# A decoder on one core: VectorE's mask for the second half of the scores goes ahead of the residual and the groups' work

### Which function is being tuned?

```python
x = _layernorm(x + L0_attn(x))                # A: causal self-attention, 16 heads of 8, and a linear part
x = _layernorm(x + L0_xattn(x, ctx, mask0))   # B: cross attention to 120 tokens
x = _layernorm(x + L0_ffn(x))                 # C: 8 experts, the gates of the best two
x = _layernorm(x + L1_attn(x))                # D: "agent" attention over a group of 4 sequences
x = _layernorm(x + L1_xattn(x, ctx, mask1))   # E: cross attention
x = _layernorm(x + L1_ffn(x))                 # F: fp8 product
# in A, B and E, for every head:
scores = q @ k.T / sqrt(8) + mask
weights = softmax(scores)
out = (weights @ v) @ Wo
```

### What was edited?

VectorE's step makes the second half of the masked scores right after the experts' products that stand before it; the residual (`back_res`), the carried values (`back_vp`) and part of the groups' work, gathered in a new function `misc_late`, follow behind it. Within `misc_late` are the normalization of C, the scale and the units of the fp8 conversion, and the statistics and normalization of F. The normalization of C is thus later in its step, and the first four agent products go one place on in the schedule.

```diff
-                             ((y + 1, 1), ("agent", 1, n)), ((y + 1, 2), ("agent", 2, n)),
-                             ((y + 2, 0), ("agent", 3, n)), ((y + 2, 1), ("agent", 4, n)),
+                             ((y + 1, 2), ("agent", 1, n)), ((y + 2, 0), ("agent", 2, n)),
+                             ((y + 2, 1), ("agent", 3, n)), ((y + 2, 2), ("agent", 4, n)),
...
-                    if (t, place) == (Y[n] + 1, 0): group_norm("C", n, acc[:, n % 2], xc)
...
-                    if (t, place) == (W[n] + 1, 0): fp8_scale(n)
-                    if (t, place) == (W[n] + 2, 0): fp8_units(n)
-                    if (t, place) == (W[n] + 5, 0): group_stats("F", n, facc)
-                    if (t, place) == (W[n] + 6, 0):
+
+            def misc_late(t):
+
+                for n in range(NG):
+                    if t == Y[n] + 1: group_norm("C", n, acc[:, n % 2], xc)
+                    if t == W[n] + 1: fp8_scale(n)
+                    if t == W[n] + 2: fp8_units(n)
+                    if t == W[n] + 5: group_stats("F", n, facc)
+                    if t == W[n] + 6:
                         dve.wait_ge(s_yout_free, 16 * (n + 1))
                         group_norm("F", n, facc, yout)
...
                 misc(t, 0)
                 if f: front_proj(f)
-                if v and not first: back_res(v)
-                if last: back_res(c)
-                if first: back_vp(v)
                 expert_weigh(rest, 2)
                 expert_hidden(alone, 3)
                 expert_hidden(joined, 0)
                 if g: scores(g, 1)
+                if v and not first: back_res(v)
+                if last: back_res(c)
+                if first: back_vp(v)
+                misc_late(t)
                 misc_product(t, 1)
                 misc(t, 1)
```

### What did one profiled run look like?

One profiled execution on the slowest core, in us unless ns is written; L12 is line 12 of the kernel. 1 busy time (PEld: TensorE's weight loads), 2 busy tenths in 40 slices (PEclk: granted clock), 3 DMA queues, 4 the chain that ended last, 5 costly groups with the idle time before them and its releaser, 6 DMA issues. The chain is left out here.

```text
span 1466.4 us, 36128 instructions
## 1 busy us (share of the span) xinstructions
PE 1272.2 (87%) x13710; PEld 869.4 (59%) x13710; DVE 1030.6 (70%) x2536; ACT 770.9 (53%) x1428; POOL 677.7 (46%) x1243
## 2 busy tenths in 40 slices
PE   4777989989999989899899989899888998898773
PEld 2455556657666666566566666566566666566542
DVE  3676676777678777877778787877778767657564
ACT  2445646655665556564665556555665544524242
POOL 4554333455434555445534555445565335435342
PEclk9899989999999999999999999999999999899887
DMA  6100000001000000000000000000000000100000
GB/s 152 48 15 1 23 15 1 23 1 29 2 9 13 12 21 9 9 23 21 1 17 15 8 22 9 9 23 21 2 9 22 8 2 8 28 1 2 22 1 15
DMA packets 43290, 24.65 MB, mean 17 GB/s; under 512 B 23408, under 2 KB 42992, under 8 KB 43120
## 3 DMA queue, kind: packets, MB, share of 16 engines
q1 hardware_dynamic: 40704, 21.43, 5.6%
q10 hardware_dynamic: 2416, 0.91, 0.3%
HBM read 20.24 MB, written 2.10 MB: 15 GB/s over the span
## 5 line engine op out<-in xcount | busy, mean ns | idle before, releaser
L935 ACT ACTIVATE P<-pR 120x512 f32<-120x512 f32 (+1 forms) x384 | 208.4, 594 | 236.3 <-PE pR L605 235.8
L1305 DVE TENSOR_REDUCE smax<-sc 128x8 f32<-128x960 f32 (+1 forms) x192 | 224.8, 1171 | 4.2 <-DVE rt L1420 0.3
L710 PE MATMUL pY<-w,ffn_buf 128*128 128x128 f32 (+1 forms) x1536 | 210.9, 280 | 10.0 <-DVE ffn_buf L1456 9.9
L710 PEld LDWEIGHTS pY<-w,ffn_buf 128*128 128x128 f32 (+1 forms) x1536 | 189.4, 192 | 23.2 <-issue 15.6
L1295 DVE TENSOR_TENSOR sc<-pR,mask 128x480 f32<-128x480 f32 x256 | 155.6, 649 | 67.0 <-PE pR L574 39.0
L1128 POOL TENSOR_TENSOR rstd<-ve,half 128x1 f32<-128x1 f32 x96 | 53.8, 561 | 278.1 <-DVE ve L1380 278.1
L1065 POOL TENSOR_SCALAR split<-qk 128x128 f16<-128x128 f32 (+1 forms) x288 | 89.2, 333 | 158.0 <-ACT vaug L910 105.8
L920 ACT ACTIVATE splitT<-pM 128x1024 f16<-128x1024 f16 x96 | 98.6, 1027 | 74.0 <-PE pM L545 73.9
L1162 POOL TENSOR_TENSOR acc<-acc,ffn_buf 128x512 f32<-128x512 f32 x64 | 81.4, 1272 | 89.4 <-DVE ffn_buf L1456 87.4
L1295 DVE TENSOR_TENSOR sc<-pR,causal 128x512 f32<-128x512 f32 x128 | 82.1, 682 | 57.3 <-PE pR L574 57.3
L1468 DVE TENSOR_TENSOR ffn_buf<-pA,ffn_buf 128x512 f32<-128x512 f32 (+1 forms) x122 | 83.7, 686 | 45.5 <-PE pA L738 25.7
(11 more groups left out here) (265 smaller groups left out, 2881.3 us busy)
## 6 DMA issues: line engine op xcount, KB each, us to landing
mask_twice<-in_mask SPq DMA_DIRECT2D x32, 120.0 KB, 3.0
x0T<-in_xT SPq DMA_DIRECT2D x8, 256.0 KB, 2.9
x<-in_x SPq DMA_DIRECT2D x8, 256.0 KB, 2.9
out<-yout SPq DMA_DIRECT2D x8, 256.0 KB, 2.3
ctxBT<-in_ctxT SPq DMA_DIRECT2D x8, 240.0 KB, 3.5
ctxET<-in_ctxT SPq DMA_DIRECT2D x8, 240.0 KB, 3.3
mask<-in_mask SPq DMA_DIRECT2D x8, 240.0 KB, 2.8
ffn_buf<-in_w SPq DMA_DIRECT2D x1, 1408.0 KB, 7.7
```

The lines of the kernel that those rows point to most:

```text
L710: last = pe.matmul(pY[:, 128 * b:128 * b + 128], Hh[0:m, c % 4, 128 * b:128 * b + 128], w2[0:m, e, q, :], start=(q == 0 and b == 0), stop= ...
L935: act.activation(P[0:mw(st), j, :, :], bank_of("T", k, j)[0:mw(st), :].rearrange("p (g c) -> p g c", g=NQ), ACT.Exp).then_inc(s_exp, 1)
L1305: dve.tensor_reduce(smax[:, u % 2, js, :], sc[:, js, :, 0:mw(st)], AX.X, ALU.max).then_inc(s_max, 1)
```

### What were the times without the change?

| what | value |
|---|---|
| time, median of 3 runs | 1469.04 us (1465.48 to 1469.19) |
| profiled execution: its time, its span | 1468.17 us, 1466.4 us |
| mean granted TensorE clock | 0.960 |
| TensorE matmul (PE) busy | 1272.2 us (87%) |
| VectorE (DVE) busy | 1030.6 us (70%) |
| ScalarE (ACT) busy | 770.9 us (53%) |
| GpSimd (POOL) busy | 677.7 us (46%) |

### What was expected?

TensorE, busy 87% of the span and in order, was taken as the limit, each step starting on GpSimd's split. A 92 us delay less 10 us and 10 us gave 72 us more: 1541 us, range 1492 to 1590 us.

### Did it help?

New time over old: 1.0817, so slower.

| what | before | after |
|---|---|---|
| time, median | 1467.26 us (1458.47 to 1469.19) | 1581.88 us (1580.9 to 1598.73) |
| ratio after to before, with its 95% interval | | 1.0817 (1.0772 to 1.0862) |
| span of the profiled execution | 1466.4 us | 1580.8 us |
| TensorE matmul busy | 1272.2 us | 1312.9 us |
| TensorE matmul idle (span less busy) | 194.2 us | 267.9 us |

The kernel became 8% slower. Of the 114.4 us that the span of the profiled execution grew, 73.7 us are idle time of TensorE and 40.7 us are longer busy time, for the same 13710 matmuls.

A forecast was written before the change was run, and what follows sets the result against it.

The forecast's parts named there:

- The term that carried the forecast: At L545: a later cross residual delays GpSimd's split, 1.7 us reaching TensorE in each of 54 steps, 92 us.
- The earlier masks: At L559 and in self-attention: TensorE's waits for the mask, 20.3 us and a few, go; counted as 10 us won.
- The moved agent product: In the schedule of agent products: the move costs nothing by itself.
- The 10 us credited to residuals that no longer stand behind group work: VectorE: in some 20 of the 54 steps group work goes behind the residual, estimated to give 10 us back.
- 51.8 us in 52 of 96 steps: At L545: idle time of TensorE's weight loads waiting for GpSimd's split, read as the split being seldom early.
- The slack of near zero: At L545: split ends at 674.95, TensorE takes it up at 675.06 in one step, 0.1 us of slack.
- The strongest way to the other side: Other steps' slack absorbs the split's delay, earlier masks return 20 us: near 1449 us; chance of faster 0.10.

The follow-up runs named there:

- the execution at 0.909: The kernel before with only the cross attention's residual put behind the second masks: 1590.48 us, 1.083 times the kernel before; its profiled execution took 1600.42 us.

### Why the prediction had the right direction and too small a sum

**The main cause.** The change is slower because VectorE now makes the cross attention's residual behind the second masks. GpSimd takes the residual's variance (`ve`) for a reciprocal root, and only behind that root does it split the queries and keys that TensorE transposes at the start of the next step (L545). So a later residual is a later start of TensorE's step. With this residual alone moved, in the kernel before, the time rose from 1470.82 to 1590.48 us; with it alone moved back, the changed kernel took 1477.33 us, against 1581.88 us for the whole change. With GpSimd's split put ahead of the root, VectorE's order staying as changed, it took 1502.89 us, so most of the loss goes through GpSimd's order.

**The term that carried the forecast held in its mechanism and its sum, but not step by step.** It said that the residual would be 1.8 us later in a step with a cross residual, that 1.7 us of it would reach TensorE because the split had 0.1 us of slack, and that 54 such steps make 92 us. In the step it was worked out from, `ve` came 2.11 us later against the second scores (2.75 less 0.64 us) and TensorE's transposes 2.06 us later (5.41 less 3.35 us). Over the kernel the waits at L545 grew from 21.2 to 119.6 us, by 98.4 us, and 91.1 us of that in the steps meant, of which the kernel's schedule has 55. But it was not 1.7 us in each of them: 41 waited, for 2.4 us on average, and 14 did not wait at all. That the sum comes out so near 92 us is in part luck.

**The step that failed: the sum had no term for TensorE's clock.** It forecast 72 us, all of it waiting; the median rose by 114.6 us, the span of the profiled execution by 114.4 us. TensorE's idle time did grow by 73.7 us of these. The other 40.7 us are matmuls that ran longer, 1312.9 against 1272.2 us for the same 13710. Behind a wait at L545 the granted clock fell to 0.50, that is 1.2 GHz, for some microseconds: 32 products of the values that take 1.08 us at full clock took 1.94 us there. TensorE was busy at that lower clock for 87.8 us before and for 197.4 us after, and 36 of the 46 stretches of it after began in a wait at L545 or within 3 us behind one. The mean granted clock fell from 0.960 to 0.924; as the waits went away it rose again, to 0.939 with the split put ahead of the root and to 0.946 with the residual back in its place. Executions differ in it, from 0.944 to 0.962 in the kernel before and from 0.906 to 0.927 in the changed one, so that the 40.7 us, from one execution of each, are not exact. The Trainium skill says in "TensorE: Matmul & The Clock Gate", Part 1, that the throttled state is the default and that activity releases it; the trace agrees, at 0.50 in the window behind the wait and 1.00 later.

**Smaller terms were mis-sized and nearly cancelled.** The earlier masks were counted at 10 us; TensorE's waits for them fell from 20.3 to 1.5 us in cross attention (L559) and from 12.8 to 0.6 us in self-attention (L555), 31.0 us in all. The moved agent product was said to cost nothing by itself; TensorE's waits for its input, the normalization of C that now stands late in VectorE's step, rose from 3.8 to 19.3 us. TensorE's waits for ScalarE's copy of the values' products (L628), a term that the sum did not have, fell from 19.5 to 6.3 us. The 10 us credited to residuals that no longer stand behind group work could not be seen apart from the rest. So the forecast's 72 us lie near the 73.7 us of idle time with terms of other sizes, and that too is in part luck.

**One row was misread.** The forecast took "51.8 us in 52 of 96 steps" at L545 for idle time of the weight loads. The view adds the waits of the matmuls and those of their weight loads, which are the same waits: it was 25 to 27 steps. Only 8.7 of the matmuls' 21.2 us were in steps in which the split stands behind a cross residual's root: with the split put ahead of the root in the kernel before, 18.6 us stayed and the time was 0.9967 times that of before. The slack of near zero, read from one step's timeline, was what bore the forecast; in the trace before, TensorE took up the split within 0.2 us of its end in 33 of the 55 steps, and later in the others.

**The strongest way to the other side fell.** It was that the slack of other steps would take the delay up and the masks would win 20 us, to 1449 us. The masks' waits did go, and 14 of the 55 steps did take the delay up; but the other 41 waited, 99.8 us in all.

### What carries over to other kernels?

Before an operation is moved back on one engine, follow its result to the next engine and read what stands behind it in that engine's program: an in-order engine hands the delay on to work that needs nothing of it. That a wait is short in the kernel before does not mean that there is room; read from the timeline by how much the chain's last operation comes ahead of its reader, and in many steps, as it differs from step to step. And price new waits of the matrix engine twice, as idle time and as the slow matmuls that follow many of them: here 73.7 and 40.7 us.

### What did the runs show of the hardware?

Waits of some microseconds, here at L545 of 3.5 us at most, can cost clock. In a window of 3 us in which TensorE was busy for 0.60 us the granted clock averaged 0.77, in the next, busy throughout, it was 0.50, then 0.59, then 1.00. Over the profiled executions matmul busy time rose as the mean clock fell: 1272.2 us at 0.960, 1291.9 at 0.939, 1312.9 at 0.924 and 1335.6 at 0.909, for the same products. The sum of idle time alone does not set the clock: the execution at 0.909 idled for 263.0 us, the one at 0.924 for 267.9 us. The Trainium skill, "Perfetto Trace Analysis", section "Identifying the Most-Contended Engine", warns that the matmuls' busy share is no good measure of how close a kernel is to its roofline, because pipelined matmuls look smaller in a trace. No run here shows that reason; these four numbers show another, that busy time also grows when the clock falls.
